# Scores and first scans moved later in the rounds of a graph attention pass

## What was changed

The scores of a window are formed in place 3 of the round, behind the addition of that place, where they were in place 2. TensorE transposes them in place 5, where it did in place 3. The first scan goes from place 4 to place 5, and the second from behind the addition of place 5 to ahead of that of place 6. All other steps keep their places, and the work itself is the same.

```diff
@@ class Attend2
     name = "a2"
     TURN, SMALL, BACK, HOT = 6, 7, 6, 1
     SUMS = 2
-    SCORES = {2: [(0, None)]}
+    SCORES = {3: [(0, None)]}
     FETCHES = {8 + k: [(1, k)] for k in range(WIN // 2)}
-    TURNS, HOT_AT, OTHER_AT = {"score": 3, "ends": 7, "spread": 10, "back": 13}, 2, 8
-    CHAIN = {"run": (4, True), "most": (5, True), "ends_in": (6, True), "ahead": (8, False), "both": (8, True), "picked": (11, True), "most_1": (12, True), "fall": (13, False), "below": (14, False)}
+    TURNS, HOT_AT, OTHER_AT = {"score": 5, "ends": 7, "spread": 10, "back": 13}, 2, 8
+    CHAIN = {"run": (5, True), "most": (6, False), "ends_in": (6, True), "ahead": (8, False), "both": (8, True), "picked": (11, True), "most_1": (12, True), "fall": (13, False), "below": (14, False)}
```

## The program it belongs to

```python
h = jnp.einsum('ni,hio->nho', x, W)
s_src = jnp.einsum('nho,ho->nh', h, a_src)
s_tgt = jnp.einsum('nho,ho->nh', h, a_tgt)
e = s_src[src] + s_tgt[tgt]
e = jnp.where(e >= 0, e, NEG_SLOPE * e)
m = jax.ops.segment_max(e, tgt, num_segments=n)
ex = jnp.exp(e - m[tgt])
denom = jax.ops.segment_sum(ex, tgt, num_segments=n)
alpha = ex / (denom[tgt] + 1e-16)
msgs = h[src] * alpha[:, :, None]
out = jax.ops.segment_sum(msgs, tgt, num_segments=n)
```

## Baseline

| What | Value |
| --- | --- |
| median of 3 runs | 3885.81 us (3882.09 to 3893.26) |
| the profiled execution | 3882.9 us, span 3881.1 us |
| TensorE (PE) busy | 2884.8 us, 74% |
| VectorE (DVE) busy | 2512.5 us, 65% |
| ScalarE (ACT) busy | 1930.3 us, 50% |
| GpSimd (POOL) busy | 2149.3 us, 55% |
| additions of the pass, L2616 | from 2480.3 to 3126.8 us of the span, 691 ns each |

### Profiler output for the unedited kernel

How to read it: one execution, slowest core, us unless ns; L and a number is a source line. 1 busy time by engine, 2 the same in 40 slices (tenths; PEclk the granted TensorE clock), 3 DMA queues, 4 the chain that set the end, 5 groups by cost and what they waited for, 6 DMA issues and landing times. The chain is left out here.

```text
span 3881.1 us, 57626 instructions
## 1 busy us (share of the span) xinstructions
PE 2884.8 (74%) x14883; PEld 1858.2 (48%) x14883; DVE 2512.5 (65%) x6144; ACT 1930.3 (50%) x6288; POOL 2149.3 (55%) x2289
## 2 busy tenths in 40 slices
PE   5488878888889798377777778488888887555555
PEld 4355544444546555255444544355555653333333
DVE  7477767777777655477777753577777874334334
ACT  0266634554543254277777742377777753222223
POOL 1555556666666542455655535666565513666665
PEclk9988879999899899688988989699999997666666
DMA  6123347777773288666666644667676534333334
GB/s 197 35 80 90 101 155 224 224 225 221 225 218 88 69 322 347 208 205 197 205 186 180 187 126 168 196 197 196 195 197 189 157 154 186 91 93 91 92 92 104
DMA packets 260608, 651.27 MB, mean 168 GB/s; under 512 B 66797, under 2 KB 115642, under 8 KB 253514
## 3 DMA queue, kind: packets, MB, share of 16 engines
q0 software_dynamic: 141840, 474.50, 41.4%
q1 hardware_dynamic: 118458, 173.08, 13.5%
HBM read 505.42 MB, written 145.27 MB: 168 GB/s over the span
## 5 line engine op out<-in xcount | busy, mean ns | idle before, releaser
L2131 POOL DMA_INDIRECT a_rows<-table,met x568 | 544.5, 959 | 407.1 <-issue 125.3
L1330 POOL DMA_INDIRECT rows_in<-table,met x416 | 404.1, 971 | 246.4 <-PE ps L1440 118.4
L3730 PE MATMUL ps<-rows_in,hot_w 128*128 128x256 f32 x832 | 340.1, 554 | 269.3 <-issue 141.4
L3672 POOL DMA_INDIRECT rows_in<-table,met x416 | 405.9, 976 | 205.9 <-issue 115.0
L3774 DVE TENSOR_TENSOR xs<-xs,ps 128x256 f32 x416 | 174.6, 420 | 357.4 <-remote 184.7
L3730 PEld LDWEIGHTS ps<-rows_in,hot_w 128*128 128x128 f32 x832 | 201.0, 266 | 408.7 <-issue 231.0
L2610 PE MATMUL ps<-a_rows,a_hot 128*128 128x260 f32 x1136 | 332.6, 424 | 77.5 <-DVE acc L2616 61.1
L3698 ACT ACTIVATE hot_w<-hot,met 128x128 f32<-128x128 f32 x416 | 160.1, 399 | 433.0 <-remote 198.6
L833 POOL DMA_INDIRECT records<-rec,rows x241 | 257.2, 1067 | 204.1 <-DVE rows L703 137.0
L2616 DVE TENSOR_TENSOR acc<-acc,ps 128x520 f32 x416 | 287.4, 691 | 113.4 <-PE ps L2610 55.4
L2131 POOL DMA_INDIRECT xs<-table,met x264 | 251.6, 953 | 153.6 <-issue 56.4
(11 more groups left out here) (484 smaller groups left out, 6449.2 us busy)
## 6 DMA issues: line engine op xcount, KB each, us to landing
a_hot_t<-one_hots SPq DMA_DIRECT2D x104, 256.0 KB
table<-stage SPq DMA_DIRECT2D x25, 1024.0 KB
rows_in<-table,met POOLq DMA_INDIRECT x832
one_hots<-hot_t SPq DMA_DIRECT2D x52, 256.0 KB
dst_row<-slot_rows SPq DMA_DIRECT2D x51, 256.0 KB
by_dst<-dst_rows SPq DMA_DIRECT2D x25, 512.0 KB
by_dst<-lo_rows SPq DMA_DIRECT2D x24, 512.0 KB
a_rows<-table,met POOLq DMA_INDIRECT x568
```

The source lines that it names most:

```text
L1330: e.indirect_dma_start(self.rows[:, n % self.RING, 0:2 * D], None, self.table, bass.IndirectOffsetOnAxis(ap=self.b.met[:, n, R_SRC:R_SRC + ...
L2131: e.indirect_dma_start(self.row(n, 0, self.width), None, self.table, bass.IndirectOffsetOnAxis(ap=b.met[:, n, self.word:self.word + 1], ax ...
L3672: e.indirect_dma_start(self.rows[:, n % self.RING, :], None, self.table, bass.IndirectOffsetOnAxis(ap=self.b.met[:, n, R_REL:R_REL + 1], a ...
L3730: e.matmul(b.ps[:, n % self.BANKS, 0:D], self.hot_w[:, n % GRP_H, :], self.rows[:, n % self.RING, :], start=True, stop=True).then_inc(self ...
```

## Timing with the edit

The kernel now needs 0.69% more time.

The changed kernel takes 3912.56 us (median of 9 runs, 3897.64 to 3919.9), the kernel before 3884.03 us (10 runs, 3877.64 to 3893.26). The ratio is 1.0069, with a 95% interval of 1.0054 to 1.0084: slower, by 27 us by that ratio (the medians differ by 28.5 us). The forecast was 3899 us, 13 us slower.

The account below looks back on a forecast made before the run. The prediction took no engine as full: TensorE, VectorE and ScalarE hold each other by short waits in 25 rounds. 30 us of delay less 17 absorbed gave +13 us, 3899 us, between 3876 and 3918 us.

Parts of the forecast that it names:

- The scores' wait on TensorE goes away, and most of it was hidden anyway: Second attention pass: TensorE's scores transpose waits 13.5 us for VectorE in 27 waits; that goes, mostly hidden already.
- The addition of chunk 2 comes no earlier, since VectorE has the same work ahead of it: VectorE in each round: its work ahead of chunk 2's addition is the same in either order, so no time is gained.
- The transpose behind the sum of chunk 4 delays the first scan and so the addition of chunk 4 by 1.2 us, which TensorE's sum of chunk 6 takes on: Transpose in place 5: chunk 4 is added at about 2818.34, not 2817.14, 1.2 us late; 30 us over 25 rounds.
- 17 of the 30 us are absorbed in later waits: Later in the round: VectorE's 1.55 us wait for TensorE and TensorE's up to 0.5 us gain take back 17 us.

## Review

### Why the prediction came out right in direction and small in size

The forecast was slower by 13 us, between 3876 and 3918 us; measured was slower by 27 us, 3912.56 us. In each round of 16 chunks TensorE sums a chunk and VectorE adds it, and the sum of chunk n waits for the addition of chunk n-2. Step by step:

**The scores' wait on TensorE goes away, and most of it was hidden anyway.** It went away. Its size was over-read: the 13.5 us added up waits at products and at weight loads. The gap between TensorE's products at the scores' transpose was 0.2 us a round, 5 us in all.

**The addition of chunk 2 comes no earlier, since VectorE has the same work ahead of it.** True as far as it goes, but the step stopped there, and this was the first miss. The work is the same and its order is not. In the old order the scores (1.2 us with their two small operations) stand between the additions of chunks 0 and 1, and a weighing (0.6 us) between those of 1 and 2. In the new one both stand between chunks 1 and 2. TensorE, two chunks ahead at most, had finished the sum of chunk 3 and idled at the sum of chunk 4: 1.36 us a round, where it had been 0.04. The addition of chunk 2 came at 4.68 us of the round instead of 4.26.

**The transpose behind the sum of chunk 4 delays the first scan and so the addition of chunk 4 by 1.2 us, which TensorE's sum of chunk 6 takes on.** The mechanism is there. The first scan, which had not waited in the rounds, waited 1.32 us a round, the addition of chunk 4 came 1.9 us late (8.87 instead of 6.97 us), 0.4 us of it from the scores' place, and TensorE's gap at the sum of chunk 6 rose from 0.26 to 1.85 us. But alone it costs nothing: with the scores put back in place 2, and the transpose and the scans left late, the scan still waited and the kernel took 3842.6 us, 0.998 (0.9965 to 0.9994) of the kernel before. To name this step alone as the cause of the loss was the second miss.

**17 of the 30 us are absorbed in later waits.** The place was roughly right and the size was not taken from rows. TensorE had 1.58 us a round of idle time at the sums of chunks 8 to 11, and all of it went. The gaps at the sums of chunks 2 to 7 grew by 2.59 us. What is over, 1.0 us, and 0.2 us more at the start of the next round are the 1.21 us a round by which TensorE's idle time grew, 30 us in 25 rounds. The forecast had 30 us of delay and 17 absorbed; it was 65 us of gaps (25 times 2.59) and 40 absorbed. The pass itself grew by 16 us in this pair of traces, where the products took 0.50 us a round less, and by 29 us in a pair on another chip, where they took the same time. So the direction came out on one of the two delays, and that the time fell into the range, near its upper end, is in part luck: the delay and the part absorbed were both taken at less than half of what they were.

**The main cause, as the runs show it:** the change puts two delays into the first half of a round. VectorE's scores starve TensorE at the sum of chunk 4, and the scan that waits for its transpose starves it at the sum of chunk 6. With either one alone left in, the gaps at the sums of chunks 2 to 7 grow by 1.3 to 1.4 us a round, those at 8 to 11 shrink by 1.4 us, and the kernel loses nothing. With both the first grow by 2.6 us, there are only 1.6 us to go at 8 to 11, and it loses 27 us. Each was taken away by itself. With the scores back in place 2, where they were before, the ratio to the kernel before fell from 1.0069 (1.0054 to 1.0084) to 0.998 (0.9965 to 0.9994); with the scans moved behind the addition of chunk 4, and the scores left late, to 0.9983 (0.9965 to 1.0001). Added alone to the kernel before, the later scores (with their transpose ahead of the sum of chunk 4) gave 0.9989 (0.9976 to 1.0002) and the later scans 1.0002 (0.9987 to 1.0017). On a second chip the changed kernel was again slower, at 1.0077 (1.0048 to 1.0107), with 5.66 us of TensorE's idle time a round against 4.41. That the pair costs what neither costs alone is shown. That this is so because idle time later in the round takes a delay up is read from the gaps, and was not tried by itself; most of the idle time that went stood behind sums that TensorE reports late, as the section on the hardware shows.

**What stays open.** With the changed kernel's transpose moved ahead of the sum of chunk 4, the scan's wait was gone and TensorE's idle time back at 4.5 us a round, but the kernel stayed slow, at a ratio of 1.0067 (1.0039 to 1.0095) and 1.006 (1.0035 to 1.0084). Its traces show part of the loss as slower products. TensorE was busy for 20.7 to 20.9 us a round, against 20.3 with the scores alone or the scans alone later, and its clock was at half, 1.2 of 2.4 GHz, for 61 and 68 us of 24 rounds, against 41 and 44 us (both traces of the kernel before lie between, at 20.5 us and 55 us). Its timed runs had a lower mean granted clock too, 0.8598 against 0.8620 on one chip and 0.8585 against 0.8618 on the other. Half of the difference of about 20 us of half clock is 0.4 us a round, which is the growth of its busy time against the kernels with one part later, and about 10 us of the pass. Against the kernel before, its pass was 8 us longer on the same chip (649.3 and 640.9 us). That the order of work in this kernel brings the clock down was not tried by itself, and the rest of its 22 us has no line in a trace.

The clock also goes with the small gains: the two kernels at 0.998 ran at a mean granted clock of 0.866 over the whole run, in 10 runs each, the one before at 0.862. Across 72 runs of six kernels (the changed one, four variants, and the kernel before), a run with a clock 0.001 above the mean of its kernel was 1.6 us shorter, so 0.004 goes with 6 us of their 8 us. I claim no gain from their order of work. For the changed kernel it was 0.8622 against 0.8618 on one chip, so the clock is not what made it slow. By the same figure the transpose ahead of the sum of chunk 4 (0.0022 and 0.0033 less) has 4 to 5 us of its 22 us from the clock.

### What to carry to other kernels

When a producer may be only two steps ahead of a consumer, moving a block of work within the consumer's order is no neutral step: look at how much work then stands between two of its releases, and keep that under the producer's time for one step, or see that nothing else in the period is late too: here the scores moved alone broke this and cost nothing. In this kernel a delay early in the round cost nothing as long as as much idle time went later in the same round, and what exceeded it was lost, so add up all delays of a change before comparing them with that idle time. Two moves that are each free need not be free together, and it may be enough to take back either of them. It is no full account: the kernel with the transpose ahead of the sum of chunk 4 had no more idle time than the others and was slow all the same.

### What the runs showed of the hardware

TensorE's recorded ends and the moment at which others go on differ by more than I had expected. In the kernel before VectorE added chunk 8 on average 1.06 us later than both the recorded end of its sum and VectorE's own last end (0.1 us taken off for the usual step from one to the next), over 0.5 us in 10 of 24 rounds; at chunks 7 to 10 together this made 2.6 us a round, in the changed kernel 0.5. In 22 of the 24 rounds at least one of these four additions came over 0.9 us late, and each time the semaphore of the sums rose right ahead of it, over 0.5 us behind the recorded end (in one round at 2570.55 us of the span, where the record of the sum ends at 2567.73). The second trace of the kernel before has 22 such rounds as well; the two of the changed kernel have 4 and none. So the idle time at the sums of chunks 8 to 11, which the delays used up, is in the main no free room in VectorE's order: both engines stand behind a sum that TensorE reports late. Why it does so there, and why it stops when the delays come earlier in the round, is not shown by any run. The Trainium skill, in "Perfetto Trace Analysis", section "Tensor Engine Instruction (MATMUL, LD_WEIGHTS)", says that the end time of TensorE's instructions is computed and not observed, and that others see the semaphore only later. This trace agrees in kind.

The clock fell behind holes in TensorE's work. In the second trace of the changed kernel it went to half 15 times in 24 rounds. Eight of these falls came 9.6 to 11.2 us into a round, right behind the holes at the sums of chunks 4 and 6. With the scores back in place 2 it fell 6 times. But the kernel before, which is faster than the changed one, has 16 falls in each of its two traces, 24 of the 32 at 14.4 to 20.1 us into a round, in or right behind holes of 2.1 to 2.9 us: the change moved the falls and did not add to them. The Trainium skill, in "TensorE: Matmul & The Clock Gate", section "HAM oscillation — how this bites in real kernels", tells of a loop in which TensorE waits about 3 to 5 us for a transfer in every pass, and the clock falls every time. This trace agrees in direction only: the longest hole of the 24 rounds was 2.9 us in the kernel before and 2.7 us in the changed one, and the clock fell behind some of them and not behind all.
